# First rows of x turned and split earlier, in a new memory layout, in a kernel that folds four residual layers into one matrix

**Profile.** One profiled execution on the slowest core, in us unless ns is written; L12 is line 12 of the kernel. 1 busy time (PEld: TensorE's weight loads), 2 busy tenths in 40 slices (PEclk: granted clock), 3 DMA queues, 4 the chain that ended last, 5 costly groups with the idle time before them and its releaser, 6 DMA issues.

```text
span 603.4 us, 9202 instructions
## 1 busy us (share of the span) xinstructions
PE 589.4 (98%) x3185; PEld 528.2 (88%) x3185; DVE 449.7 (75%) x795; ACT 235.4 (39%) x460; POOL 124.9 (21%) x138
## 2 busy tenths in 40 slices
PE   8999999999999999999999978899999999999998
PEld 7999999899999999999778866688888888888887
DVE  3588998999989837987757999958383838384744
ACT  4444233445233118335543666433242333333331
POOL 2101010013000000635320545040404040403120
PEclk9999999999999999999999998899999999999999
DMA  9962220362000000000304200121212122221201
GB/s 264 255 173 86 97 81 1 43 197 93 1 1 1 1 1 1 2 1 1 36 1 79 71 0 1 53 88 53 87 52 87 56 83 67 72 73 66 94 12 70
DMA packets 57826, 37.71 MB, mean 62 GB/s; under 512 B 26684, under 2 KB 51516, under 8 KB 57796
## 3 DMA queue, kind: packets, MB, share of 16 engines
q1 hardware_dynamic: 57796, 37.31, 22.1%
HBM read 28.91 MB, written 8.39 MB: 62 GB/s over the span
## 4 chain that ended last, share of the span: by engine, by line
PE 82%; DVE 11%; SPq 4%; issue 2%; DMA 1%; ACT 0%; DVEq 0%
PE acc L1746 38%; PE acc L1628 27%; PE aux L1746 4%; PE acc L1867 4%; DVE q L1187 2%; SPq L448 2%; PE acc L1869 2%; PE aux L1618 2%; DVE t_lo L1342 1%; DVE qtmp L1186 1%; PE acc L1875 1%; PE acc L1876 1%; PE aux L1704 1%; DMA a_t<-in_L_cond_lora_A_dram 1%; DVE left_lo L1366 1%
## 5 line engine op out<-in xcount | busy, mean ns | idle before, releaser
L1628 PE MATMUL acc<-hg_hi,w_hi 128*128 128x352 f32 (+2 forms) x384 | 87.4, 335 | 1.2 <-DVE w_lo L1091 1.2
L1628 PE MATMUL acc<-hg_lo,w_hi 128*128 128x352 f32 (+2 forms) x384 | 86.0, 331 | 0.0
L1628 PE MATMUL acc<-hg_hi,w_lo 128*128 128x352 f32 (+2 forms) x384 | 85.8, 331 | 0.0
L1628 PEld LDWEIGHTS acc<-hg_hi,w_hi 128*128 128x128 f32 x384 | 66.4, 188 | 2.7 <-DVE w_lo L1091 1.8
L605 POOL TENSOR_TENSOR xr<-xr 128x512 f32<-128x512 f32 x32 | 40.8, 1297 | 133.2 <-DVE left_lo L1366 131.7
L1628 PEld LDWEIGHTS acc<-hg_hi,w_lo 128*128 128x128 f32 x384 | 67.3, 188 | 0.0
L1628 PEld LDWEIGHTS acc<-hg_lo,w_hi 128*128 128x128 f32 x384 | 67.3, 188 | 0.0
L1187 DVE TENSOR_TENSOR q<-q,qtmp 128x1024 f32<-128x1024 f32 x48 | 59.8, 1246 | 1.7
L1366 DVE TENSOR_TENSOR left_lo<-xr,left_hi 128x512 fp32r<-128x512 f32 x64 | 46.5, 735 | 15.2 <-ACT left_hi L906 13.8
L1746 PE MATMUL acc<-t_hi,left_hi 128*128 128x512 f32 x128 | 52.9, 413 | 0.0
L906 ACT CAST left_hi<-xr 128x512 fp32r<-128x512 f32 x64 | 39.4, 622 | 33.3 <-DVE xr L1360 24.4
(11 more groups left out here) (279 smaller groups left out, 1245.5 us busy)
## 6 DMA issues: line engine op xcount, KB each, us to landing
x_st<-in_x_dram SPq DMA_DIRECT2D x64, 128.0 KB, 2.8
out_dram<-part SPq DMA_DIRECT2D x31, 256.0 KB, 2.8
g<-in_L_cond_W_dram SPq DMA_DIRECT2D x8, 512.0 KB, 7.3
w_st<-in_L_cond_W_dram SPq DMA_DIRECT2D x8, 512.0 KB, 5.2
a_t<-in_L_cond_weight_dram SPq DMA_DIRECT2D x8, 512.0 KB, 6.1
w_raw<-in_L_cond_weight_dram SPq DMA_DIRECT2D x8, 512.0 KB, 3.7
a_raw<-in_L_cond_lora_A_dram SPq DMA_DIRECT2D x5, 128.0 KB, 3.6
a_raw<-in_L_cond_lora_A_dram SPq DMA_DIRECT2D x20, 32.0 KB, 2.0
```

Of the source, the lines that this page charges most:

```text
L1628: last = pe.matmul(acc[0:a.shape[-1], slot, bank * BANK:bank * BANK + c1 - c0], a[:, k, :], b[:, k, c0:c1], start=(at == 0 and n == 0), st ...
```

**Starting point.**

| what | value |
|---|---|
| median of 3 runs | 604.67 us (603.34 to 604.87) |
| profiled execution, its own time | 605.14 us |
| its span | 603.4 us |
| TensorE matmul (PE) busy | 589.4 us, 98% |
| VectorE (DVE) busy | 449.7 us, 75% |
| ScalarE (ACT) busy | 235.4 us, 39% |
| GpSimd (POOL) busy | 124.9 us, 21% |
| chain that ended last | PE 82%, DVE 11% |

**Computes.**

```python
x = x + L0(x)   # x @ W0.T + 0.5 * (x @ A0[label0]) @ B0.T
x = x + L1(x)   # x @ quantised(W1 + 0.5 * B1 @ A1).T  (+ 0.5 * B1 @ A1)
x = x + L2(x)   # x @ W2.T + 0.5 * (x @ A2[label2]) @ B2.T
x = x + L3(x)   # x @ W3.T + 2 * top-2 gated experts: logits x @ Wr.T, h = x @ A3, out h @ B3
return x        # x is (8, 256, 1024) float32, all W are 1024 x 1024
```

**Modification.**

- Loading of the first row block of x is issued after the fourth `M6` product of stage C and no longer after `V2`; it is turned on VectorE before `V2`, and the second block after the first `M5`. Their high and low parts follow at once, as do the parts of the expert columns in `e_all`.
- GpSimd selects the labels' columns and does the left sums of the first batch before its `T3` and `T4` sums. Some fills move behind the last `M3`, and the last `T3` sum follows them.
- `B3` turned is split from PSUM directly, without the copy `b3_f`.
- Many tiles get new addresses. In the first batch the order of splits and of the gating on VectorE and ScalarE, and the place of the two turns of the gated values on TensorE, are changed.
- In the quantising of the last row block of `W1` one of its steps goes behind a split.

```diff
-            sp.wait_ge(c_step, nth(C_STEPS, "V2"))
+            sp.wait_ge(c_step, nth(C_STEPS, "M6", HALF - 1))
             load_x(0)
             (20 loads of A0 follow, then the second row block)
@@ GpSimd
-            (memsets of tsel, vb_lo) 
             D22 sums; wait for A0
+            pool.wait_ge(c_step, nth(C_STEPS, "V2"))
             select_both(first_l0, first_l2)
-            for k in range(HALF): T3 sum
+            left_sums(0)
+            for k in range(HALF - 1): T3 sum
+            pool.wait_ge(c_step, nth(C_STEPS, "M3", HALF - 1))
+            (memsets of tsel, vb_lo)
+            T3 sum of k = HALF - 1
             for k in range(HALF): T4 sum
-            pool.wait_ge(vb_done, 5)
+            pool.wait_ge(vb_done, 6)
             mixer(first_l2)
-            left_sums(0)
@@ ScalarE
-            copy_low_rank("V2")
-            act.copy(b3_f[:], aux[:, :]).then_inc(b3_copied, 1)
+            left_high(0, "A12")
+            left_high(0, "A11")
+            copy_low_rank("V2")
+            for half in range(2):
+                act.copy(b3_hi[half][:], aux[:, half * HD:(half + 1) * HD]).then_inc(b3_hd, 1)
@@ VectorE, stage C
+                if n == 6:
+                    x_turn(0, 0)
+            left_low(0, "A12")
+            left_low(0, "A11")
             add_low_rank("V2")
+            for half in range(2): b3_lo from aux and b3_hi
             for n, (name, p) in enumerate(by_turns("M5", "M3")):
                 c_finish / c_left_low(28 + n)
-                if n == 1: b3_lo from b3_f
-                if n == 3: x_turn(0, 0)
-                if n == 6: x_turn(0, 1)
+                if n == 0: x_turn(0, 1)
+                if n == 1: left_low(0, "A21"), left_low(0, "A22")
+                if n == 5: others_low(slice(0, KT), 1)
-            left_low(0, "A12"), left_low(0, "A11")
             right_low("B11", k) for all k
-            others_low(slice(0, KT), 1)
             sel_low(2)
-            left_low(0, "A21"), left_low(0, "A22")
@@ VectorE, first batch
-            T2 parts, S2, best_two(0), m_low(1), gated(0), S1, T1 parts, best_two(1), gated(1), g_low(0), S3, T3 parts, S4
+            T4 and T2 parts with S2, m_low(1), S1, T1 parts, best_two(0), gated(0), S3, third_low(0), g_low(0),
+            third_low(1..3), best_two(1), gated(1), S4
@@ TensorE, first batch
-                M6: range(3), turn_g(0), range(3, HALF)
+                M6: range(HALF)
+                M5: range(HALF - 1), turn_g(0), range(HALF - 1, HALF)
-                M7: turn_g(1) after k = 0
+                M7: turn_g(1) after k = 2
```

More of the change, by code:

```diff
@@ L103, in left_count @@
         return count(b, LEFT, name, ahead)
-    RIGHT = (("B11", 0), ("B11", 1), ("B11", 2), ("B11", 3), ("B21", 0), ("T4", 0), ("B21", 1), ("T4", 1), ("B21", 2),
-             ("T4", 2), ("T2", 0), ("B21", 3), ("T2", 1), ("T4", 3), ("T2", 2), ("T2", 3),
+    RIGHT = (("B11", 0), ("B11", 1), ("B11", 2), ("B11", 3), ("B21", 0), ("B21", 1), ("T4", 0), ("T4", 1), ("B21", 2),
+             ("B21", 3), ("T4", 2), ("T4", 3), ("T2", 0), ("T2", 1), ("T2", 2), ("T2", 3),
              ("T1", 0), ("T1", 1), ("T1", 2), ("T1", 3), ("B22", 0), ("B22", 1), ("B22", 2), ("B22", 3))
@@ L230, in build @@
         ce = place("ce", 196608, [P, KT, C_W])
-        t1, t1_lo = place("t1", 121600, [P, HALF, HD]), place("t1_lo", 121600, [P, HALF, HD], F32R)
-        t4, t4_lo = place("t4", 24576, [P, HALF, HD]), place("t4_lo", 24576, [P, HALF, HD], F32R)
+        t1, t1_lo = g[:, 0:HALF, HD:D], g_lo[:, 0:HALF, HD:D]
+        t4, t4_lo = place("t4", 0, [P, HALF, HD]), place("t4_lo", 0, [P, HALF, HD], F32R)
         t2, t2_lo = place("t2", 16384, [P, HALF, HD]), place("t2_lo", 16384, [P, HALF, HD], F32R)
-        R_HI = {"B11": place("b11_hi", 0, [P, HALF, HD], F32R), "B22": place("b22_hi", 8192, [P, HALF, HD], F32R),
+        R_HI = {"B11": place("b11_hi", 129792, [P, HALF, HD], F32R), "B22": place("b22_hi", 8192, [P, HALF, HD], F32R),
                 "T1": place("t1_hi", 146176, [P, HALF, HD], F32R), "T3": place("t3_hi", 154368, [P, HALF, HD], F32R),
                 "B21": place("b21_hi", 162816, [P, HALF, HD], F32R), "T4": place("t4_hi", 171008, [P, HALF, HD], F32R),
-                "T2": place("t2_hi", 179200, [P, HALF, HD], F32R)}
-        e_all = place("e_all", 103936, [P, KT, 2 * E_W], F32R)
+                "T2": place("t2_hi", T_LO, [P, HALF, HD], F32R)}
+        e_all = place("e_all", 179712, [P, KT, 2 * E_W], F32R)
         def operand(op, k):
@@ L249, in right_hi @@
             return R_HI[op][:, k]
-        xr = [place("xr0", 84480, [P, KT, P]), place("xr1", 88576, [P, KT, P])]
-        left_hi = place("left_hi", 129792, [P, 4, HALF, P], F32R)
-        left_lo = place("left_lo", 42240, [P, 4, HALF, P], F32R)
+        xr = [place("xr0", 121600, [P, KT, P]), place("xr1", 125696, [P, KT, P])]
+        left_hi = g_lo[:, 0:HALF, 0:HD].rearrange("p s (k r) -> p s k r", k=HALF)
+        left_lo = g_lo[:, HALF:KT, 0:HD].rearrange("p s (k r) -> p s k r", k=HALF)
         RAW = {"A11": xr[0][:, 0:HALF], "A12": xr[0][:, HALF:KT], "A21": xr[1][:, 0:HALF], "A22": xr[1][:, HALF:KT],
@@ L261, in build @@
         PART_OF = {"M1": 0, "M6": 1, "M5": 2, "M7": 3, "C11": 0, "C12": 1, "C22": 2, "C21": 3}
[L262 to L265, removed]
+        a0_raw = place("a0_raw", 28672, [P, KT, LABELS * R])
+        sel_raw = g[:, :, D:D + 2 * R]
+        c_hi, c_lo = place("c_hi", 66816, [P, LABELS * R], F32R), place("c_lo", 67456, [2 * R, LABELS * R], F32R)
@@ L266, in build @@
+        x_st = place("x_st", 24576, [P, D])
         b3_raw = place("b3_raw", 20480, [P, KT, E, RE])
[L267 to L280, removed]
+        b3_lo = place("b3_lo", 33792, [P, D], F32R)
@@ new lines, in build @@
+        b3_hi = [place(f"b3_hi{h}", 37888 + 2048 * h, [P, HD], F32R) for h in range(2)]
+        at_row = [slice(HD + 128 * n, HD + 128 * (n + 1)) for n in range(4)]
+        vb_hi, vb_lo = place("vb_hi", 192512, [P, D], F32R), place("vb_lo", 206080, [P, C_LOW2], F32R)
+        vx_hi = g_lo[:, 7, HD:HD + NR]
+        tsel_h, tsel_l = g_lo[:, 7, HD + NR:HD + NR + P], g_lo[:, 7, HD + NR + P:HD + NR + 2 * P]
+        vt = g_lo[:, 4, HD:HD + 2 * P].rearrange("p (h r) -> p h r", h=2)
+        vm = g_lo[:, 4, HD + 2 * P:HD + 4 * P].rearrange("p (h r) -> p h r", h=2)
@@ L283, in row @@
+        hl = [g[:, 5, HD + E_W * h:HD + E_W * (h + 1)] for h in range(2)]
+        gate = g[:, 5, HD + 2 * E_W:HD + 2 * E_W + 96]
+        top_i = place("top_i", 84480 + 4 * (5 * C_LOW2 + HD + 2 * E_W + 96), [P, 8], U32)
+        hgt_h, hgt_l = [g_lo[:, 6, w] for w in at_row[0:2]], [g_lo[:, 6, w] for w in at_row[2:4]]
+        v_sb = place("v_sb", 179200, [P, 2, 2 * R])
+        hg = place("hg", 206080 + 4 * C_LOW2, [P, E, RE])
         def row(n, rows=slice(0, P), width=D):
@@ L351, in build @@
         dve_chain = sem("dve_chain")
-        b3_t, b3_copied, b3_hd, b3_done = sem("b3_t"), sem("b3_copied"), sem("b3_hd"), sem("b3_done")
+        b3_t, b3_hd, b3_done = sem("b3_t"), sem("b3_hd"), sem("b3_done")
         bp_part = sem("bp_part")
@@ L630, in _ @@
                 c_left_sum("S4", "A12", "S2", p, ALU.subtract)
-            pool.wait_ge(c_step, nth(C_STEPS, "V1b"))
+            for p in range(HALF):
+                pool.wait_ge(c_split, nth(C_LEFT, "S3", p))
+                c_left_sum("D22", "S2", "S3", p, ALU.add)
+            pool.wait_ge(tables, 2)
+            first_l0, first_l2 = label(0, 0), label(1, 0)
+            pool.wait_ge(a0_in, 16 * LABELS * QUARTERS)
+            pool.wait_ge(c_copied, nth(C_COPIED, "E2", HALF - 1))
+            pool.wait_ge(c_step, nth(C_STEPS, "V2"))
+            select_both(first_l0, first_l2)
+            left_sums(0)
+            for k in range(HALF - 1):
+                pool.wait_ge(t_sum, sum_count("T1", k))
+                pool.tensor_tensor(operand("T3", k), operand("B22", k), operand("T3", k), ALU.subtract).then_inc(t3_sum, 1)
+            pool.wait_ge(c_step, nth(C_STEPS, "M3", HALF - 1))
             pool.memset(tsel_h[:].bitcast(F32), 0.0).then_inc(zeroed, 1)
@@ L640, in _ @@
             pool.wait_ge(vb_zero, 1)
[L641 to L655, removed]
+            k = HALF - 1
+            pool.wait_ge(t_sum, sum_count("T1", k))
+            pool.tensor_tensor(operand("T3", k), operand("B22", k), operand("T3", k), ALU.subtract).then_inc(t3_sum, 1)
             for k in range(HALF):
@@ L896, in _ @@
                     c_right_high(op, k)
-            copy_low_rank("V2")
-            act.wait_ge(b3_t, 1)
-            act.copy(b3_f[:], aux[:, :]).then_inc(b3_copied, 1)
             def left_high(b, name, ahead=0):
@@ L925, in vb_high @@
             def vb_high(half):
-                act.copy(vb_hi[half * 2 * R:(half + 1) * 2 * R, :], bp[:, 0:C_LOW2]).then_inc(vb_hd, 1)
+                rows = slice(half * 2 * R, (half + 1) * 2 * R)
+                act.copy(vb_hi[rows, :], bp[:, 0:D]).then_inc(vb_hd, 1)
```

(169 more changed lines are left out.)

**Effect.** New time over old: 0.9974, so close to no change.

The changed kernel takes 603.05 us (median of 18 runs, 602.10 to 604.93) against 604.81 us beside it (18 runs): a ratio of 0.9974, 95% interval 0.9965 to 0.9983, so 1.8 us won where 6.5 were forecast. The time lies near the upper end of the range; the gain, 0.26%, falls into the outcome "within 0.3%", which was given a chance of 0.13 (the interval reaches from 0.17% to 0.35%).

A forecast was written before the change was run, and what follows sets the result against it. The prediction took most of the kernel as TensorE-bound, but the hand-over to the first batch as VectorE-bound. Terms of 5.4 and 2.1 us made 7.5 at most, about 6.5 counted: 598.2 us, 8 in 10 between 593.5 and 603.5.

The forecast's parts named there:

- VectorE sets the pace at the hand-over: From stage C to the first batch, 360 to 385 us: VectorE's work bounds the kernel, costing TensorE some 7 us.
- the first rows' splits can leave it: At the hand-over: the first rows' low parts (2.95 and 1.28 us) and expert columns (1.19 us) can move forward.
- the sum of 6.5 us: Chain of waits at the hand-over: shortened by 7.5 us at most, of which about 6.5 us was counted as gain.
- 5.4 us for the moved splits: VectorE's list at the hand-over: moving low parts and expert columns into stage C takes 5.4 us from the chain.
- The later gating: First batch: gating moved behind the parts of T1 finishes later but feeds the products sooner; no size given.
- these splits go to a part of stage C where VectorE has slack: Stage C: VectorE has slack where the 5.4 us of low parts and expert columns are moved to.
- the strongest way to the other side: Second row block's load behind 20 A0 loads: VectorE stalls some 4 us, gain used up, about 607 us; no separate chance.
- moving GpSimd's left sums away gives 2.1 us: At 360 to 370 us: without GpSimd's first left sums, VectorE's slowed low part gives back about 2.1 us.
- moved tiles only as possible waits: Tiles with new addresses: new waits on them, together with a VectorE stall, could take the time to about 607 us.

**Why the gain was there and the time was not.**

**Main cause.** The change won 6.2 us at the hand-over to the first batch (from the first product of that batch to the expert columns of the second, 45.05 us before and 38.85 after) and gave 5.4 us back in two places: 3.24 us in two late products, `M5` and `M3`, of stage C, the matrix product ahead of the batches, where VectorE now waited for a transfer and was then slowed by GpSimd, and 2.15 us in the loop over the later batches, where new tile addresses slowed TensorE's matmuls. Another 0.76 us were won ahead of stage C's product `M6`. That leaves 1.57 us between the last matmuls in the profiles, and 1.8 us in the times, 604.81 to 603.05.

- *That VectorE sets the pace at the hand-over, and that the first rows' splits can leave it.* Right. The prediction saw some 7 us there, 4.9 of idle TensorE and about 2 of lower clock, and the first batch got 6.2 us shorter: TensorE's waits in it fell from 7.9 to 4.5 us, and the other 2.8 us were no waiting. The granted clock, which was 0.74, 0.92 and 0.78 in the three stretches between 360 and 385 us after TensorE had stood idle, is 1.00 in all of them (over the whole first batch 0.92 before and 1.00 after). That the sum of 6.5 us came so near to these 6.2 is partly luck, since its terms, 5.4 us for the moved splits and 2.1 for GpSimd's sums, are not borne out: with the sums alone put back, 3.98 of the 6.2 us go, which leaves some 2.2 for the splits, the new order of the gating and the rest, and these were not separated. The later gating itself won nothing: TensorE's waits for the gated values grew from 2.1 to 2.8 us.

- *That these splits go to a part of stage C where VectorE has slack.* This is the step that failed; the sum set the cost of moving them to stage C at nothing. VectorE's slack there lay ahead of about 325 us (in the kernel before 0.88 and 2.56 us busy of 5 in the stretches from 310 and from 320 us, but 4.76 from 330 to 335), and the second row block's work came behind that. VectorE takes its list in order, and the turn of that block now waited for a load that SyncE issued only after 20 loads of A0; VectorE stood still for 3.63 us. The prediction had named this as the strongest way to the other side, at 4 us, and left it out of its sum. Its length was right, but it did not use up the whole gain: the gap came in stage C and cost TensorE 3.24 us there. With that load issued first, and nothing else changed, the wait is gone, stage C's `M5` and `M3` take 22.34 us instead of 25.37, and the kernel takes 601.15 us, although the first batch gives 1.09 us of that back.

- *That moving GpSimd's left sums away gives 2.1 us.* The term counted only the place they left, and there it was too small (3.98 us, as told above, with the clock that fell again). But they were set against VectorE's work near 330 us, where the low parts and sums took 1.5 to 1.8 us instead of 0.7. Put back alone, they give stage C's `M5` and `M3` their 22.13 us again and make the first batch 3.98 us longer; the kernel takes 604.0 us, not clearly different from the change. Over VectorE's instructions of 512 columns with two SBUF inputs from 320 to 386 us, what those that took over 0.75 us took above 0.69 us comes to 10.0 us before, 11.1 after, 11.6 with the sums put back and 10.3 with the load first, where the split of the expert columns took another 1.1 us longer (worked out from the traces): the slowing moves, and does not go. The hole in stage C needed both, the wait and the sums right behind it; taking away either closed it.

- *What the sum left out: the new places.* The prediction mentioned moved tiles only as possible waits. But the stationary tiles of all later batches (the ones that TensorE loads as weights), and the low part of one right operand, now lie in rows of 4640 bytes, each row 32 bytes further off the other tiles modulo 256, and TensorE runs a matmul of 512 columns every 231 ns (median) instead of 227. That is 0.33 us in each batch and 2.15 us to the end, with no idle time to show it. With the tiles shifted inside their rows by 0 to 224 bytes, so that all start at one offset modulo 256, the period is 29.53 us as before (29.57), and the kernel takes 600.15 us. That is 2.9 us by the medians and 2.3 by the loop in the profile; the two kernels were not timed side by side, so the loop is the better measure. By the time won when each is mended, this is the larger of the two losses: 2.3 us against 1.9 for the load.

- *Small step before stage C.* Reordering one step of the quantising took away a gap of 0.53 us of TensorE at about 200 us. The stretch up to stage C's `M6` also differs by up to 0.9 us between the kernels that all have this edit (289.88 to 290.75), so no more than that gap is put down to it.

The Trainium skill bears on GpSimd's part: its page "SBUF — State Buffer", section "SBUF: two separate sides", says that VectorE with two SBUF inputs and GpSimd share a port pair that is held for a whole instruction, so that the other blocks. The traces agree: beside GpSimd's sums the two-input instructions took 1.5 to 1.8 us instead of 0.7, and one that reads PSUM kept its 0.68. One took 4.03 us across a run of three sums of 3.74 us, which is more than one instruction's hold.

With the tiles shifted and the second row block loaded first the kernel takes 599.43 us, within 1.3 us of the forecast 598.2. So the two losses make up 3.6 of the 4.9 us by which the changed kernel missed the forecast. What remains in the first batch, waits of 2.8 us in all for the gated values among them, was not taken apart.

**What to carry to other kernels.**

Work moved forward on an in-order engine brings its transfers forward too: follow each one to its issuing queue, and see what stands before it there. An operation moved off a contended place is only won if the place it goes to has room for it. And when tiles move, compare the pace of the matmuls in a stretch without waits, start to start: here a layout with rows of 4640 bytes, 32 more than a multiple of 256, cost 1% of the pace of the loop without any idle time in the profile.

**What the runs showed of the hardware.**

In this kernel the start of TensorE's SBUF operands relative to one another changes the pace of its float32 matmuls of 512 columns: with all of them at one offset modulo 256 bytes they follow each other, undisturbed, every 226 to 227 ns, and, in the median, every 231 ns with the stationary tiles and one moving operand's low part in rows 32 to 224 bytes off. Shifting the tiles back, and nothing else, brought the period of a batch from 29.90 to 29.53 us. The kernel before shows it within one product: in stage C, where only the low part of T3, a moving operand, lies in such rows, the pace is 227, 226 and 227 ns in the row at offset 0, and it turns to 235, 233 and 233 ns from the matmul with the row 32 bytes off on. An interruption (a turn of a tile) also leaves the next few matmuls at 228 to 236 ns; with tiles at one offset the pace settles at 227 again, in the changed kernel it does not. Which part of the chip this comes from, and whether tiles 64 or 128 bytes apart would still keep the pace, was not tried.
